# Segment sums of a graph network: the wait for a gathered tile moved from TensorE to ScalarE, a ring check on every fourth gather, and eight record columns moved from TensorE to GpSimd

**Profiler page.** One profiled execution on the slowest core, in us unless ns is written; L12 is line 12 of the kernel. 1 busy time (PEld: TensorE's weight loads), 2 busy tenths in 40 slices (PEclk: granted clock), 3 DMA queues, 4 the chain that ended last, 5 costly groups with the idle time before them and its releaser, 6 DMA issues. The chain is left out here.

```text
span 3541.1 us, 66399 instructions
## 1 busy us (share of the span) xinstructions
PE 2333.4 (66%) x7718; PEld 1529.3 (43%) x7719; DVE 1715.8 (48%) x4742; ACT 826.4 (23%) x3034; POOL 2055.3 (58%) x2127
## 2 busy tenths in 40 slices
PE   3898655655566999960455555699655556459980
PEld 1454333333365666640233333344333333356650
DVE  8778555555452222215455555422555555643338
ACT  1344333333220222210122222111222222102220
POOL 3777477777476777765677777100777777014430
PEclk9999777678766999985777777799677777659995
DMA  1100244434112111112544434000333333022223
GB/s 53 38 2 2 67 127 126 147 125 125 55 39 79 32 33 33 32 24 74 165 125 126 125 114 125 27 18 27 102 113 102 101 114 100 29 102 63 63 57 107
DMA packets 133460, 275.93 MB, mean 78 GB/s; under 512 B 48017, under 2 KB 78331, under 8 KB 129926
## 3 DMA queue, kind: packets, MB, share of 16 engines
q0 software_dynamic: 91360, 195.35, 19.2%
q1 hardware_dynamic: 35302, 72.96, 5.8%
q10 hardware_dynamic: 6720, 6.77, 0.6%
HBM read 237.86 MB, written 37.08 MB: 78 GB/s over the span
## 5 line engine op out<-in xcount | busy, mean ns | idle before, releaser
L631 POOL DMA_INDIRECT seg_table_G<-table,wbuf x1248 | 1183.4, 948 | 746.8 <-DMA wbuf<-records 283.4
L727 PE MATMUL bank<-seg_table_G,seg_table_hot 128*128 x2640 | 987.8, 539 | 876.7 <-SPq L617 436.0
L727 PEld LDWEIGHTS bank<-seg_table_G,seg_table_hot 128*128 128x128 f32 x2640 | 653.9, 268 | 1210.6 <-issue 1064.2
L672 DVE TENSOR_TENSOR wbuf<-wbuf,bank 128x256 f32 (+1 forms) x1320 | 557.8, 423 | 318.3 <-PE bank L727 287.7
L709 ACT ACTIVATE seg_table_wl<-wbuf,minus 128x1 f32 x1320 | 373.9, 294 | 918.5 <-DVE seg_table_hot L665 503.2
L197 POOL DMA_INDIRECT records<-rec,pos_dst x416 | 405.6, 975 | 126.9 <-issue 126.9
L665 DVE TENSOR_SCALAR seg_table_hot<-iota_row,seg_table_wl 128x128 f32<-128x128 f32 x880 | 266.2, 303 | 329.7 <-issue 246.8
L1101 ACT ACTIVATE ff_hT<-bank,ff_b 128x128 f32<-128x128 f32 x704 | 194.5, 377 | 643.3 <-PE bank L1060 643.3
L1068 PE MATMUL bank<-wbuf,ff_hT 128*128 x1408 | 325.8, 381 | 7.8 <-ACT ff_hT L1101 3.5
L1050 PE MATMUL bank<-wbuf,ff_xT 128*128 x704 | 327.9, 602 | 1.7 <-DVE ff_xT L1114 1.4
L356 PE MATMUL bank<-wbuf 128*128 128x416 f32 x800 | 290.2, 524 | 52.1 <-ACT wbuf L322 52.1
(11 more groups left out here) (230 smaller groups left out, 1805.8 us busy)
## 6 DMA issues: line engine op xcount, KB each, us to landing
seg_table_G<-table,wbuf POOLq DMA_INDIRECT x1248
wbuf<-in_m_w SPq DMA_DIRECT2D x8, 2048.0 KB
wbuf<-in_m_w SPq DMA_DIRECT2D x16, 1024.0 KB
slots_y<-ff_y SPq DMA_DIRECT2D x56, 128.0 KB
records<-rec,pos_dst POOLq DMA_INDIRECT x416
table<-wbuf SPq DMA_DIRECT2D x2, 3200.0 KB
tokens_x<-wbuf ACTq DMA_DIRECT2D x10, 640.0 KB
cb_Y<-tokens_y SPq DMA_DIRECT2D x5, 1280.0 KB, 6.1
```

What stands on the lines that cost most here:

```text
L631: pool.indirect_dma_start(G[:, a:a + D], None, table[:, :], bass.IndirectOffsetOnAxis(recs[:, t + 1, 0:1].bitcast(i32), 0))\
L672: dve.tensor_tensor(a, a, banks[b][:, 0:WIDE], ALU.add).then_inc(s_acc, 1)
L727: pe.matmul(banks[b][:, 0:WIDE], hot[:, b, :], G[:, ds(at[j], WIDE)], start=True, stop=True)\
```

**Timings so far.**

| | before |
|---|---|
| median of 3 runs | 3542.64 us (3540.67 to 3543.27) |
| the profiled execution | 3542.89 us, span 3541.1 us |
| mean granted TensorE clock | 0.805 |
| PE busy | 2333.4 us (66%) |
| PEld busy | 1529.3 us (43%) |
| DVE busy | 1715.8 us (48%) |
| ACT busy | 826.4 us (23%) |
| POOL busy | 2055.3 us (58%) |

**Computes.**

```python
edge_index = jnp.stack([src, dst])
x = x + _L0_gnn_ref(_layernorm(x), src, dst, edge_weight, W, b)
#   messages = edge_val[:, None] * x[edge_col]
#   agg = segment_sum(messages, edge_row, 3125);  agg @ W.T + b
x = x + _L0_ffn_ref(_layernorm(x)[None], ...)[0]
x = x + _L1_gnn_ref(_layernorm(x), edge_index, ...)
#   twice: agg = segment_sum(x[src], dst, 3125) / max(cnt, 1)
#          agg @ Wl.T + bl + x @ Wr.T
x = x + _L1_ffn_ref(_layernorm(x)[None], ...)[0]
```

**Patch.** The number of record columns that TensorE places goes from 200 to 192, so GpSimd sends 224 instead of 216. GpSimd checks s_seg only where t is a multiple of four, and then for the gather three ahead. ScalarE waits for the pair's gather before it reads the record. TensorE no longer waits for the gather itself and no longer loads the tile numbers into registers; its wait for the one-hot matrix stands for both.

```diff
-BYPE = 200
+BYPE = 192
 BYPOOL = EC - BYPE
@@ gpsimd
                     for t in range(EC):
                         if t % (GB // 2) == 0:
                             at_least(pool, s_done, t - GB // 2)
-                        at_least(pool, s_seg, t - DEEP + NB)
+                        if t % 4 == 0:
+                            at_least(pool, s_seg, t + 3 - DEEP + NB)
@@ scalar
                                 at_least(act, s_hot, (t - 1) * UN + (b + 1))
+                                act.wait_ge(s_done, tile[j])
                                 r = recs[:, ds(tile[j], 1), :].rearrange("p a f -> p (a f)")
@@ tensor
-                            tile = load(mybir.EngineType.PE, GATHERS, t * UN + 4 * h, 4, 1, EC)
                             at = load(mybir.EngineType.PE, DEEP_AT, t * UN + 4 * h, 4, 0, (DEEP - 1) * AW)
                             for j in range(4):
                                 b = 4 * h + j
                                 pe.wait_ge(s_hot, t * UN + (b + 1))
                                 at_least(pe, s_acc, (t - 1) * UN + (b + 1))
-                                pe.wait_ge(s_done, tile[j])
                                 pe.matmul(...)
```

**Estimate beforehand.** The prediction took TensorE's turns to bound the placement's end and GpSimd's gathers to pace the three pair loops. It summed 3542.6 - 11 + 4 + 4 - 3 to about 3536 us and forecast 3535 us, range 3520 to 3552.

**Effect.** The edit saved 3.8% of the run time.

The changed kernel takes 3407.89 us (median of 4 runs, 3405.75 to 3409.21) against 3542.91 us before. The ratio is 0.962, with a 95% interval of 0.9603 to 0.9636: 135 us faster. The span of the profiled execution went from 3541.1 to 3405.3 us, at a mean granted TensorE clock of 0.805 in both.

The account below looks back on a forecast made before the run.

Parts of the forecast that it names:

- the placement: End of record placement: eight fewer TensorE turns of 1.39 us each end the stage about 11 us sooner.
- dropped ring checks: GpSimd in the pair loops: dropping three checks of four gives almost nothing, at most 6 us; 3 us taken back.
- stricter check: GpSimd's ring check at t - 4 pairs instead of t - 7: 4 us of new stalls early in the loops together.
- longer chain: Ends of the pair loops: landing, ScalarE, VectorE and TensorE in sequence add some 1.3 us per loop, 4 us in all.
- The step that failed first: Three pair loops: GpSimd sets the pace with 0.95 us busy per gather; TensorE's shorter register load is off the path.
- The second step that failed: Pair loops: 80 gaps behind the relay, some 37 us above the floor, come from landings and stay as they are.
- The step that GpSimd's eight more sends fit in its 36.4 us of idle time: Placement stage: eight more sends cost GpSimd 11.2 us, which fits inside its 36.36 us idle before the first gather.
- The forecast's way to the other side: Pair loops: four-gather lead too short, 0.3 us stalls on 312 checks, about 3625 us, or 3547 us; slower had chance 0.18.

**Why the prediction was wrong.**

The forecast was 3535 us, 3520 to 3552, and the kernel took 3407.9 us. It added up 11 us less for the placement, 3 us less for dropped ring checks, 4 us more for a stricter check and 4 us more for a longer chain. These terms are worth about 7 us together, and the main cause was missing from the sum: that the direction came out right owes little to the reasons given for it.

**The main cause.** The pair loops before were paced by TensorE's instruction queue. A turn of four pairs took 5.19 us, against 4.73 us for the gathers of four pairs. In it stood two register loads of 1.67 us each and, per pair, a wait instruction that costs 0.11 us even when it is met. The change took one load and four waits out, some 2.1 us of a turn, so the gathers set the pace: the loops went from 577.7, 574.9 and 573.5 us to 538.2, 529.8 and 529.0 us, 129 of the 136 us in span. In three stretches of the loops, 830 us in all, TensorE's queue had no pause of over 0.13 us between two entries before the change; after it, the pauses of over 0.3 us came to 301 us. Loads and waits add up in one queue, and what they are worth depends on the pace they must meet. With the load alone put back (turn 4.77 us) the kernel took 3420.2 us, with a met wait per pair alone 3406.7 us, with both 3541.7 us, no different from before (ratio 1.0001, 0.9991 to 1.0012), and 3542.4 us where the wait put back was for a constant long reached.

**The step that failed first** said that GpSimd sets the pace of the loops, and put TensorE's shorter register load off the path; the wait that TensorE lost had no term at all. Together they were worth 134 us (3541.7 less 3407.9). It was drawn from GpSimd's pitch of 1.25 us per gather, and 416 such gathers are 520 us. The loops took 573 to 578 us, 39 to 40 us of that behind the start of the last gather, with 31 pairs still to do. The prediction took no reading of the end of a loop, where that stood. A deep ring lets the faster producer look unhindered almost to the end: of TensorE's lag of some 50 us per loop (110 turns, 0.46 us each) the gathers showed 15 to 16 us as gaps over their usual 0.30 us, and most of the rest came when they were done.

**The second step that failed** put the 80 long gaps behind SyncE's relay (0.77 us in the mean) down to late landings, and left them as they were. Only four were left after. They came back, 69 of them, with a load and a constant wait put back on TensorE, which have nothing to do with landings. They were the ring check being held by TensorE's pace. All 80 stand ahead of a gather t whose number is a multiple of eight, the only ones that wait both for the relay to reach t - 8 and for TensorE to finish t - 7 pairs. In 78 of them the gather began 0.75 us after TensorE's matmuls of pair t - 7 ended, while the relay had long reached t - 8: 8.8 to 9.8 us before in the gaps of over 0.6 us. After the change TensorE falls behind no more: the finished additions are about level with the gather's number by gather 192 and 9 to 14 pairs ahead at gathers 352 and 384. The profile named the wrong one of two semaphores.

**The placement** was forecast at 11.1 us less and gave 7.5 us in the trace, and 6 us by the times: with 200 columns placed by TensorE again the kernel took 3413.8 us. The step that GpSimd's eight more sends fit in its 36.4 us of idle time did not hold. Of that time some 7 us lay behind TensorE's last placement, and 10 us were the last landing and GpSimd's DRAIN at the end of the stage, so only 19.4 us were free; the two engines' shifts, 11.6 us later for GpSimd and 9.4 us earlier for TensorE, and a DRAIN of 9.2 in place of 8.6 us used up more than that. GpSimd ended the stage, 2.3 us behind TensorE, and the load of the records was issued 3.2 us behind TensorE's last placement, against 1.1 us before. That TensorE itself gained 9.4 us and not 11.1 stays open; in other runs with eight columns fewer it was 10.5 to 11.5 us.

**The dropped ring checks** were to give 3 us back. With the check put ahead of every gather again (3400.0 us), the gathers' part of the loops was 6.2 us shorter, so every fourth check saves nothing; a met check hides in the gap of 0.30 us.

**The stricter check** was put at 4 us of new stalls early in the loops, and that same 6.2 us is its measured size: right in kind.

**The longer chain** (landing, ScalarE, VectorE, TensorE) was put at 4 us at the ends of the loops. After the last gather's start 8.6 to 12.3 us remain, which hold the landing and the chain; how much the longer chain adds was not measured by itself. With load and wait put back on TensorE, longer chain and stricter check together made the three loops 6.7 us longer than before the change, against the 8 us forecast for both. The forecast's way to the other side, that the short lead of four gathers would not close in time, did not come about: in the last three quarters of each loop the gathers lose less than 1 us in all to gaps above 0.30 us.

A page of the Trainium skill bears on the wait: "Perfetto Trace Analysis", section "Per-instruction lifecycle: what the profiler-reported window actually captures", says that for an instruction that only the sequencer handles, the profiler reports the execution alone, while fetch, decode and the semaphore wait lie outside. The trace agrees: the wait is shown with 51 ns, and cost 0.11 us of the turn; a register load's instructions (the load, 4.7 register operations and 4 asserts in the mean) sum to 1.03 us shown, and took 1.67 us.

**What to carry to other kernels.**

Before you name the engine that paces a loop with a deep ring, read how much work the consumer still has when the producer's last piece is out; here a tail as long as the ring, 31 pairs at 32 slots, told that the consumer set the pace. Register loads, address arithmetic and waits of a short loop body are not in the busy time, so compare the distance between the starts of two turns with the busy time in one, look whether the engine's queue ever pauses, and move such instructions to the engine that has slack. When two costs share one queue, put each back alone and both together: near the pace of another engine the wait alone looked free and the load alone cost 12 us, and the two together cost 134 us, 4%. Before you move work into an engine's idle time, see what else that time already holds, such as the landing and the DRAIN at the end of a stage.

**What the runs showed of the hardware that was not expected.**

A wait that is met costs TensorE's queue 0.11 us as an instruction of its own, twice the 51 ns that the profile shows, and 1,320 of them were worth 121 us where the queue was the bound and nothing where it was not. A load of four values into registers of TensorE took 1.67 us, of which the load proper is 0.33 us. GpSimd's DRAIN at the end of the placement stage took 8.6 us behind 216 sends and 9.2 us behind 224, and is in no busy time. On GpSimd a met wait ahead of an indirect DMA did not lengthen the gap of 0.30 us between two of them.
